# Loops over layers and batches written out in a transformer block on one core

**Profiler page.** The page is one execution under the profiler, slowest core; times in us unless marked ns, Lnnn a source line. Parts: engine busy times, 40 slices in busy tenths (PEclk is TensorE's granted clock), DMA queues, the critical chain, the costliest instruction groups (busy, mean ns, idle before and its releaser), DMA issues.

```text
span 1859.9 us, 51381 instructions
## 1 busy us (share of the span) xinstructions
PE 1729.8 (93%) x19280; PEld 1018.1 (55%) x19280; DVE 1555.2 (84%) x3401; ACT 1091.2 (59%) x1936; POOL 1154.6 (62%) x543
## 2 busy tenths in 40 slices
PE   3899999989999998999997999999999999999986
PEld 1555555545555554555554555555565555565552
DVE  5979999969999986899996899998797788788852
ACT  1647566555665664656655566566576576576561
POOL 2766677656766765667774676776565575665640
PEclk9999999989999998999998999999999999999998
DMA  3000001000001000000100000010000010000001
GB/s 110 2 2 2 0 1 47 2 17 2 1 0 32 17 1 17 2 0 1 47 2 18 2 1 0 2 47 2 16 2 0 1 47 2 14 2 0 1 2 45
DMA packets 23040, 23.58 MB, mean 13 GB/s; under 512 B 2080, under 2 KB 20160, under 8 KB 22080
## 3 DMA queue, kind: packets, MB, share of 16 engines
q1 hardware_dynamic: 22848, 20.99, 3.8%
HBM read 19.93 MB, written 1.05 MB: 11 GB/s over the span
## 4 chain that ended last, share of the span: by engine, by line
PE 76%; DVE 13%; issue 5%; POOL 2%; DMA 1%; ACT 1%; DVEq 0%; POOLq 0%; ACTq 0%; SPq 0%
PE banks L394 16%; PE banks L497 16%; PE banks L482 11%; PE banks L421 7%; PE banks L534 7%; PE banks L451 5%; PE banks L467 4%; PE banks L546 4%; PE banks L407 2%; DVE oraw L953 2%; POOL pn L1211 1%; DVE ss L990 1%; PE banks L445 1%; DVE ms L980 1%; PE banks L634 1%
## 5 line engine op out<-in xcount | busy, mean ns | idle before, releaser
L1201 POOL TENSOR_TENSOR rot<-rot,ny 128x1024 f32<-128x1024 f32 x192 | 365.3, 1903 | 297.0 <-DVE ny L870 290.6
L1191 POOL TENSOR_TENSOR rot<-rot,ms 128x1024 f32<-128x1024 f32 x192 | 453.7, 2363 | 58.0 <-DVE ms L980 58.0
L394 PE MATMUL banks<-wqk,xsa 128*128 128x512 f32 x768 | 410.6, 628 | 19.3 <-DMA wqk<-in_wqkv 13.5
L975 DVE TENSOR_TENSOR rot<-banks,tab 128x512 f32<-128x512 f32 x384 | 259.9, 677 | 114.3 <-ACT sq L696 99.8
L497 PE MATMUL banks<-yT,mh 128*128 128x512 f32 x768 | 349.7, 594 | 0.0
L1211 POOL TENSOR_TENSOR pn<-sm,rinv 128x1024 f32<-128x1024 f32 x96 | 182.7, 1903 | 244.3 <-DVE rinv L1027 232.6
L741 ACT ACTIVATE yT<-banks 128x512 f32<-128x512 f32 x384 | 210.3, 594 | 176.7 <-PE banks L482 175.5
L696 ACT ACTIVATE sq<-banks 128x512 f32<-128x512 f32 x384 | 229.2, 600 | 131.9 <-PE banks L394 131.9
L980 DVE TENSOR_TENSOR ms<-banks,tab 128x256 f32<-128x256 f32 x768 | 285.7, 413 | 0.0
L482 PE MATMUL banks<-pT,xd 64*128 64x256 f32 x1536 | 254.9, 412 | 4.5 <-issue 2.4
L421 PEld LDWEIGHTS banks<-consts,rot 128*128 128x128 f32 x1536 | 180.8, 142 | 114.7 <-issue 102.3
(11 more groups left out here) (105 smaller groups left out, 2112.6 us busy)
## 6 DMA issues: line engine op xcount, KB each, us to landing
wqk<-in_wqkv SPq DMA_DIRECT2D x6, 1024.0 KB, 5.1
wv_s<-in_wvt SPq DMA_DIRECT2D x6, 512.0 KB, 6.2
wo_s<-in_wo SPq DMA_DIRECT2D x6, 512.0 KB, 7.4
w_s<-in_w SPq DMA_DIRECT2D x6, 341.0 KB, 3.1
w_s<-in_w SPq DMA_DIRECT2D x6, 192.0 KB, 3.0
out<-rot SPq DMA_DIRECT2D x4, 256.0 KB, 2.5
qk_vec<-in_qks SPq DMA_DIRECT2D x6, 128.0 KB, 3.1
tab_base<-in_ftab SPq DMA_DIRECT2D x1, 512.0 KB, 3.5
```

Source lines behind the costliest of these rows:

```text
L394: mm(ps[:, PROJ_BANK[i], :], xsa[:, c:c + P], wqk[:, n * 512:(n + 1) * 512], start=True, stop=True).then_inc(S["qk_full"], 1)
L975: nc.vector.tensor_tensor(rot[:, t % 2, heads, :], src, tab[:, 2 * s, t, :].unsqueeze(1).to_broadcast([P, 8, E]), ALU.mult)
L1191: g.tensor_tensor(rot[:, off % 2, heads, :], rot[:, off % 2, heads, :], ms[:, off % 2, heads, :], ALU.add).then_inc(S["join_done"], 1)
L1201: g.tensor_tensor(rot[:, off % 2, heads, :], rot[:, off % 2, heads, :], ny[:, off % 2, heads].unsqueeze(2).to_broadcast([P, H, E]), ALU.mu ...
```

**Starting point.**

- time, median of 3 runs: 1856.83 us (1855.52 to 1858.43)
- the profiled execution's own time: 1861.73 us
- its span in the trace: 1859.9 us
- instructions: 51381
- busy: PE / PE weight loads / DVE / ACT / POOL: 93% / 55% / 84% / 59% / 62%
- mean granted TensorE clock: 0.971
- granted clock, 403 to 413 us: 0.50
- granted clock, 418 to 423 us: 1.00
- chain that ended last, by engine: PE 76%, DVE 13%, issue 5%, POOL 2%
- instruction queues q8, q14: 125 packets, 2.05 MB; 67 packets, 0.55 MB

**Reference program.**

```python
xn = _layernorm(x)
x = x + _L0_attn_ref(xn, ...) + _L0_ffn_ref(xn, ...)

# _L0_attn_ref: attention among the 16 heads (of 8) of each token
q = apply_rope((xn @ Wq + bq).reshape(B, T, 16, 8))
k, v = split(((xn @ Wdown + bdown) @ Wup + bup).reshape(B, T, 16, 16))
att = softmax(einsum('bthd,btgd->bthg', q, apply_rope(k)) / sqrt(8))
out = einsum('bthg,btgd->bthd', att, v).reshape(B, T, 128) @ Wout + bout

# _L0_ffn_ref: 6 layers
for i in range(6):
    x = attn_layer(shift_tokens(x), Wqkv[i], q_scale[i], k_scale[i], Wo[i]) + x
    x = ffn_layer(shift_tokens(x), ln_g[i], ln_b[i], W1[i], b1[i], W2[i], b2[i]) + x
...
def attn_layer(x, Wqkv, qs, ksc, Wo):
    q, k, v = heads(x @ Wqkv)                       # 16 heads of 64
    q, k = rotary(l2norm(q) * qs), rotary(l2norm(k) * ksc)
    out = local_attention(q, k, v)                  # own window of 32 tokens and the one before
    return out @ Wo
def ffn_layer(x, g, bln, W1, b1, W2, b2):
    a, gate = split((layernorm(x) * g + bln) @ W1 + b1)
    return a * gelu(gate) @ W2 + b2
```

**Patch.**

`run_turns`, by which TensorE, ScalarE, VectorE and GpSimd walk through the turns, has no loops any more: all 26 turns are written out, with `build` before each layer's first full turn, and every count that an engine waits for is a constant. SyncE's loop over the layers' weight loads is written out too. The turns are the same, in the same order.

```diff
--- before.py
+++ after.py
@@ -273,22 +273,11 @@
 
 
 
-            def rest(l, attention):
-                at = lambda i: i if attention else None
-                build(Turn(l * B + 1, None, None, None), l)
-                with eng.Fori(1, B - 1) as b:
-                    turn(Turn(l * B + b, (l, b - 1), (l, b), (l, b + 1), at(b - 1), l + 1))
-                last = isinstance(l, int) and l == L - 1
-                turn(Turn(l * B + (B - 1), (l, B - 2), (l, B - 1), None if last else (l + 1, 0), at(B - 2), l + 1))
-                if not last:
-                    turn(Turn(l * B + B, (l, B - 1), (l + 1, 0), (l + 1, 1), at(B - 1), l + 1))
-            turn(Turn(-1, None, None, (0, 0)))
-            turn(Turn(0, None, (0, 0), (0, 1)))
-            with eng.Fori(0, B) as l:
-                rest(l, True)
-            for l in range(B, L):
-                rest(l, False)
-            turn(Turn(UNITS, (L - 1, B - 1), None, None, None, L))
+            unit = lambda v: (v // B, v % B) if 0 <= v < UNITS else None
+            for v in range(-1, UNITS + 1):
+                if v % B == 1 and v < UNITS:
+                    build(Turn(v, None, None, None), v // B)
+                turn(Turn(v, unit(v - 1), unit(v), unit(v + 1), (v - 1) % TILES if 1 <= v <= B * TILES else None, (v + B - 1) // B))
 
         assert B == TILES
         block = ctx.enter_context(nc.Block())
@@ -322,8 +311,7 @@
                 sp.dma_start(w2_s[:, :, :], layer(w2).rearrange("l (c k) n -> k (l c) n", k=P)).then_inc(S["ffn_loaded"], 16)
                 sp.dma_start(fv[:, :], layer(fvec).rearrange("l k n -> k (l n)")).then_inc(S["ffn_loaded"], 16)
 
-            load_layer(0)
-            with sp.Fori(1, L) as l:
+            for l in range(L):
                 load_layer(l)
 
             sp.wait_ge(S["x_done"], B + L * B)
```

**Effect.** The kernel now needs 1.5% less time.

With the loops written out the kernel took 1828.14 us (median; 1823.38 to 1836.49) beside 1857.63 us (1855.52 to 1859.53) for the kernel before: a ratio of 0.9846, 95% interval 0.9808 to 0.9884, or 29 us less.

A forecast was written before the change was run, and what follows sets the result against it. TensorE was taken to bound the kernel, busy 93% of the span. Outer-loop stops 21 us, half clock 15.6 us, and counts and entry 2 us sum to 39 us of 1856.8, hence 1818 us, range 1804 to 1836 us.

The forecast's parts named there:

- the three jumps back of TensorE's outer loop: At these jumps TensorE stands 7.46, 6.78 and 7.53 us with nothing to wait for; written out, about 21 us should go.
- half clock behind it: Behind each outer-loop stop TensorE runs at half the granted clock: 5.2 us for each stop, 15.6 us for three.
- the stretch that the forecast priced at 5.2 us of half clock: From the first weight-product matmuls to the transposes of the probabilities: 18.28 us behind a stop, 11.90 us without one.
- The turns outside the inner loop "are straight already and hardly stop": Reason for giving little weight to straight code, fetched anew in all 24 turns, making the kernel slower.
- the risk that straight code falls short in the score matmuls: A 1.69 us stop in each of 96 tiles would cost 162 us, giving 1980 us; given little, slower overall 0.05.
- ScalarE, VectorE and GpSimd stand as well, so none of them works ahead: At the outer loop's three jumps back the other engines were said to stop along with TensorE.
- busy without a gap: TensorE in the half-clock stretch behind each stop; the reason to count all of its 5.2 us.
- 2 us for counts computed in registers and the entry to the first layer: Register counts and the entry to the first layer may give another 2 us when written out.
- Nothing from the jumps back of the inner loop: Inner-loop jumps, over two turns of each layer, show no gap on TensorE, so no gain was counted.

**Why the prediction was right, and where it was wrong.**

**The main cause, right.** The prediction put the gain in the three jumps back of TensorE's outer loop: 21 us of standing still and 15.6 us of half clock behind it, 37 us. A turn is one pass over a unit of 512 tokens. The turns with those jumps took 88.8, 88.3 and 87.3 us before and 75.8, 75.1 and 79.6 us after. The first two are 13.1 us less each, against 12.2 us forecast for each; the third is 7.7 us less, and a new stop of 2.46 us fell into it. Behind the start of layer 1 the granted clock was 0.50 before and 1.00 after, the first 15 matmuls of the layer's weight product took 1.10 us in place of 2.08 us, and the stretch that the forecast priced at 5.2 us of half clock is 4.9 us shorter (13.43 us in place of 18.28 us). With the outer loop alone written out and the inner one kept, the same three turns took 75.1, 75.9 and 75.1 us. So the jumps back of the outer loop, each a stop of about 7 us with half clock behind it, are the main cause of the measured 29 us: in the profiled execution they gave 33.9 us, and the rest of the kernel took some of it back.

**Why a jump costs that, only suspected in the prediction, shown by the runs.** TensorE's code comes in packets, or pages, of 256 instructions (154 packets for 39408 records). Its branch took 3.8 to 4.6 us when it jumped back over a whole layer, and 83 ns when it fell through. The loop's first instruction happened to be the last of its page, so a second fetch of 3.1 to 3.4 us came behind it. With TensorE's code in the looped kernel shifted by 32 instructions, the stops fell from 21.8 to 15.1 us together, and the kernel took 1851.5 in place of 1855.3 us. Shifted by a whole page of 256, they stayed at 6.65 to 6.80 us each. Shifted by 128, the inner loop's jumps in layers 0 to 4 turned from 0.25 us to 3.9 to 4.6 us, and the kernel took 1895.2 us.

**The turns outside the inner loop "are straight already and hardly stop": the step that failed.** The prediction named the risk that straight code falls short in the score matmuls. It gave a price of 162 us for a stop in every tile, as an unlikely way to a slower kernel, and put nothing in the sum, since the turns outside the inner loop hardly stopped. But in the looped kernel each of those turns had the same place in its pages in four layers, so a place that costs nothing was repeated four times. (So is one that costs: the looped kernel with 128 instructions ahead has a stop of 2.3 to 3.7 us in the score matmuls in each of the four layers.) Written out, the places differ from turn to turn. Page borders with more than 1 us between the records on their two sides rose from 4 (6.3 us together) to 11 (19.3 us), with half clock behind some of them, and the turns without an outer jump, with the tail, came out 13.7 us slower in the profiled execution. A second pair of traces, both kernels with TensorE's code a whole page later, has 11.7 us. The forecast put this term at nothing, and it is the largest part of the way from the forecast 39 us to the measured 29. That the page borders are its cause is shown by moving them: with 128 instructions put ahead of the same written kernel it took 1818.9 us, a ratio of 0.980 (0.979 to 0.982) to the kernel before, where the change itself has 0.985 (0.981 to 0.988) and the change shifted by a whole page, less the 18.6 us by which its start was held up, 0.984. Measured on a chip where the kernel before takes 1855.3 us, that is 36 us less. So the forecast of 39 us left out a cost that depends on where the borders happen to fall.

**"ScalarE, VectorE and GpSimd stand as well, so none of them works ahead": half right, and it hid a step.** At the jump into layer 1, ScalarE and VectorE have stops of their own, 2.7 us each from the branch to the next record, covered by TensorE's 7 us. VectorE then worked again from 399.85 us while TensorE stood until 403.12 us, and GpSimd was at work until 399.65 us and had no stop at its jump at all (0.2 us). With TensorE alone written out the kernel took 1846.6 us, 13 us less; with all but TensorE written out 1850.5 us, 5 us less; both together 29 us. The parts do not add up because, once TensorE's jump is gone, its weight product waits for ScalarE's copy, which is at ScalarE's jump: 14.0 us of such waits against 7.3 us with all engines written out, with half clock behind them. In the stretch that the forecast called busy without a gap, TensorE waits for this copy too, 1.16 us before and 1.26 us after, which changes nothing in the sum.

**2 us for counts computed in registers and the entry to the first layer: too small.** The counts are worth more: with the engines beside TensorE counting in constants and TensorE still looped, the 12 turns of layers 0 to 3 without an outer jump are 0.4 us shorter on average, some 5 us in all, and that kernel took 5 us less than before. In the total this is hidden under the new stops. The entry is not shown to be worth anything: its turn went from 64.7 to 59.7 us, but in that one execution of the kernel before the granted clock was 0.64 and 0.68 between 100 and 110 us. In two other runs with TensorE's loops kept and its page positions unchanged it was 1.00 there, and the turn took 60.0 and 60.6 us.

**Nothing from the jumps back of the inner loop: right for this kernel, by luck.** They took 0.23 to 0.25 us. In five of the six layers the body of 1,661 to 1,693 instructions lay within seven pages; in the last it reached into an eighth and was still short, but took 4.76 us in another run at the same place. When only the outer loop was written out, three of six reached into an eighth page, took 4.1 to 4.7 us, and the kernel came to 1847.6 us: more than half of the gain was lost again.

The Trainium skill, "Advanced Engine Details and Errata", section "Control Flow Timing", has about 108 ns for a compare-and-branch. In the trace of before the outer loop's branches on VectorE, ScalarE and GpSimd (40 to 67 ns) and TensorE's fall-through (83 ns) are below that, TensorE's jumps to a page that was held are twice that (0.23 to 0.25 us), and its jumps to a page that was not are some forty times that (3.8 to 4.6 us).

Not settled: why the two longest new stops (3.31 and 2.46 us) are longer than the rest. Both have loads of weights in them: at the first the DMA engines were at a share near 0.9 up to 882 us, and the packet with TensorE's next page moved from 882.3 us on. Over all runs, the eight stops in the score matmuls of 2.3 us or more (up to 3.7 us) all have a load of weights in them, and the longest without one is 2.23 us. That points to loads that delay a page, but no run took a load away.

**What to carry to other kernels.**

A loop on TensorE was nearly free here only while its body was held: within seven pages of 256 instructions, counted from where it happened to begin (of eight cases that reached into an eighth page, seven were fetched anew). A jump back beyond that cost 4 to 7 us of standing still, and about 5 us more at half clock behind the long ones, so compare the duration of the loop's branch on each engine before deciding which loop to write out, and write out all engines that meet at the jump. Straight code isn't free either: where a page border falls into a run of short matmuls the engine may wait for code. 128 instructions ahead moved the written kernel's ratio from 0.985 to 0.980 and a looped one by 40 us to the worse, so two versions that differ by half a per cent may differ in nothing but the position of their code.

**What the runs showed of the hardware that was not expected.**

- TensorE's taken branch: 0.23 to 0.25 us to a page that is held, 3.3 to 5.8 us to one that isn't, and 2.9 to 3.4 us more where the target is the last instruction of its page.
- A tile's 128 score matmuls are 256 instructions, as many as a page, in 1.7 us of TensorE's busy time (161.9 us for 96 tiles); where a page border there stopped TensorE for over 1 us, it was for up to 3.7 us.
- The 64 one-column matmuls on fp32 tiles are 256 instructions of TensorE, four each, and took 27.5 us, 0.43 us each; the 64 on bf16 tiles are 128, two each.
- At the outer loop's jumps ScalarE and VectorE have 2.6 to 3.0 us in the kernel before, and up to 3.9 us in other runs, from the branch to the next record, while the branch itself takes 45 to 67 ns: the stop shows as time behind the branch and not in it.
